# Two-layer gated cross-attention and experts: second attention in steps of two sequences, token groups of 10 and 6

## The diff under test

Group 0 has 10 sequences (27 blocks), group 1 has 6 (19 blocks); TURN, the step of A after which group 0 is routed, goes from 8 to 10. C takes chunks of four tiles (two sequences): the mask goes into PSUM by one product over four tiles, each score product has 128 columns (its own 64 keys and 64 of the next sequence that nobody reads), one transpose turns the weights of two tiles, and values are kept on both halves of the partitions so that a step's value products use 64 rows each from either half. The first group is combined at one pair of tiles per block from block 30 on, its third layer norm is computed inside B, and POOL normalises its tiles; the logits of its tiles are made on PE right after the last step of C, ahead of the six other sequences' last layer norm.

```diff
-TURN = BG
+TURN = 10
+GT = (TPB * TURN, T - TPB * TURN)
+NBS = tuple(2 * n * P // SW + E - 1 for n in GT)
...
 # SyncE
-            sp.wait_ge(s["b_sc0"], 16 * 2 * TG)
+            sp.wait_ge(s["b_sc0"], 16 * 2 * GT[0])
...
 # GpSimd
+            scatter(0, range(0, GT[0]))
+            scatter(1, range(GT[0], T))
+            gather(0)
+            pool.wait_ge(s["ln3_in"], 1)
+            normed_again(range(0, GT[0] // CT), 3, "c_z")
+            gather(1)
+            pool.wait_ge(s["ln4_in"], 1)
+            normed_again(range(0, GT[0] // CT), 4, "p_z")
...
 # ScalarE, in B
+            last = NBS[0] + 3 + GT[0] // 2
+            with act.Fori(0, last, 2) as n:
...
+            layer_rstd(3, 4, slice(0, GT[0]))
+            act.preload_act_table(ACT.Silu)
+            for n in range(last, NALL - 2, 2):
...
 # ScalarE, from C on
+            c_group(range(0, GT[0] // CT))
+            layer_rstd(3, 5, slice(GT[0], T))
+            layer_rstd(4, 6, slice(0, GT[0]))
             act.preload_act_table(ACT.Exp)
+            c_group(range(GT[0] // CT, CHUNKS))
+            for c in range(0, GT[0] // CT):
+                d_route_evac(c)
+            layer_rstd(4, 7, slice(GT[0], T))
...
 # TensorE
+            def c_scores(c):
+                u = c % 2
+                pe.wait_ge(s["c_zt"], c + 1)
+                wait(pe, s["c_exp"], c - 1)
+                mm(big[u][:, 0:CW].rearrange("p (t k s) -> p t k s", t=CT, k=2)[:, :, 0, :], ident[:, :],
+                   cell[:, CT * c:CT * c + CT, :], start=True, stop=False, skip_group_check=True)
+                for t in range(CT):
+                    b = TPB * c + t // TPB
+                    ins = mm(big[u][:, t * P:(t + 1) * P], zt_c[:, u, t * P:(t + 1) * P], k1[:, b:b + 2, :],
+                             start=False, stop=True, skip_group_check=True)
+                ins.then_inc(s["c_s"], 1)
...
+            def c_group(chunks):
+                for c in chunks:
+                    c_weights(c)
+                    if c + 1 in chunks:
+                        c_scores(c + 1)
+                    c_values(c)
+                    if c + 2 in chunks:
+                        c_tz(c + 2)
...
+            for c in range(0, GT[0] // CT):
+                d_route(c, ("p_z", c + 1))
+            for c in range(GT[0] // CT, CHUNKS):
+                d_route(c, ("r_z", c + 1 + CHUNKS - GT[0] // CT))
+            d_logits(CHUNKS - 1)
...
 # VectorE
+            for n in range(NBS[0] + 3, NALL):
+                t = 2 * (n - NBS[0] - 3)
+                if t == GT[0]:
+                    layer_norm(3, 4, slice(0, GT[0]))
+                    dve.sem_inc(s["ln3_in"], 1)
                 y_out(n, n % DEEP)
+                if t < GT[0]:
+                    combine(t)
...
+            for c in range(mid):
+                if c + 1 < mid:
+                    c_max(c + 1)
+                c_add(c)
+                if c < len(pairs):
+                    combine(pairs[c])
+            for t in pairs[mid:]:
+                combine(t)
+            layer_norm(3, 5, slice(GT[0], T))
+            for c in range(mid, CHUNKS):
+                normalize(3, CT * c, CT, "c_z", z_all[:, CT * c:CT * c + CT, :])
+            layer_norm(4, 6, slice(0, GT[0]))
+            dve.sem_inc(s["ln4_in"], 1)
```

More of the change, by code:

```diff
@@ L44 @@
 CW = CT * P
[L45 to L48, removed]
+TURN = 10
+GT = (TPB * TURN, T - TPB * TURN)
+G0 = (0, GT[0])
+GR = len(GT)
+TG = max(GT)
+BG = B // 2
 SW = 256
-NB = 2 * TG * P // SW + E - 1
-ROWS = NB * SW
+NBS = tuple(2 * n * P // SW + E - 1 for n in GT)
+NB = max(NBS)
+NB0 = (0, NBS[0])
+NALL = sum(NBS)
 DEEP = 4
@@ L163, in build @@
         ot = sb("ot", [P, N])
[L165 to L171, removed]
+        k1 = sb("k1", [P, B + 1, S])
+        v1 = sb("v1", [P, B, D])
+        nm1 = sb("nm1", [P, 2, CT])
+        e1 = sb("e1", [P, 2, CT, S])
+        sum1 = sb("sum1", [P, 2, CT])
+        inv1 = sb("inv1", [P, 2, CT])
+        pt1 = sb("pt1", [P, 2 * P])
         lg = sb("lg", [P, T, E])
@@ L180, in build @@
         hot16 = sb("hot16", [P, T, E], BF16)
-        tot = sb("tot", [P, E, TG])
-        cum = sb("cum", [P, E, TG])
+        tot = sb("tot", [P, E * TG])
+        cum = sb("cum", [P, E * TG])
         ranks = sb("ranks", [P, TG, E])
@@ L274, in nth @@
             return 16 // DEEP * (n - r) + 16
-        slots_in = [nc.dram_tensor(f"slots_in{g}", (ROWS, D), F32, kind="Internal").ap() for g in range(GR)]
-        slots_out = [nc.dram_tensor(f"slots_out{g}", (ROWS, D), F32, kind="Internal").ap() for g in range(GR)]
+        slots_in = [nc.dram_tensor(f"slots_in{g}", (NBS[g] * SW, D), F32, kind="Internal").ap() for g in range(GR)]
+        slots_out = [nc.dram_tensor(f"slots_out{g}", (NBS[g] * SW, D), F32, kind="Internal").ap() for g in range(GR)]
         def block_rows(tables, g, n):
             rows = tables[g].rearrange("(n t p) d -> p n t d", p=P, t=SW // P)
-            return rows[:, bass.ds(n - NB * g, 1), :, :].squeeze(1)
+            return rows[:, bass.ds(n - NB0[g], 1), :, :].squeeze(1)
         LOADS = {"ld_ctx": 1, "ld_kv": 2, "ld_const": 2, "ld_keys": 2, "ld_q": 5, "ld_v": 1, "ld_rest": 4, "ld_c": 4,
@@ L329, in _ @@
             sp.wait_ge(s["pool_setup"], 1)
-            for rows in slots_in:
+            for g, rows in enumerate(slots_in):
                 sp.dma_start(rows.rearrange("(p r) d -> p r d", p=P),
-                             zero_e[:, 0:D].unsqueeze(1).broadcast_to([P, ROWS // P, D])).then_inc(s["xs_clear"], 16)
+                             zero_e[:, 0:D].unsqueeze(1).broadcast_to([P, NBS[g] * SW // P, D])).then_inc(s["xs_clear"], 16)
             sp.wait_ge(s["b_pos"], 1)
@@ L356, in _ @@
             sp.dma_start(token_no[:, :], a["token_no"]).then_inc(s["ld_e1"], 16)
-            with sp.Fori(DEEP, NB - DEEP + 1 - NB % DEEP, DEEP) as n:
+            rest = NBS[0] % DEEP
+            with sp.Fori(DEEP, NBS[0] - rest - DEEP + 1, DEEP) as n:
                 for i in range(DEEP):
                     block_load(0, n + i, i, store_g=0)
-            for n in range(NB - NB % DEEP, NB):
+            for n in range(NBS[0] - rest, NBS[0]):
                 block_load(0, n, n % DEEP, store_g=0)
             sp.wait_ge(s["b_pos"], 2)
-            sp.wait_ge(s["b_sc1"], 16 * 2 * TG)
-            for n in range(NB, NB + DEEP):
+            sp.wait_ge(s["b_sc1"], 16 * 2 * GT[1])
+            for n in range(NBS[0], NBS[0] + DEEP):
                 block_load(1, n, n % DEEP, store_g=0)
-            rest = (NB - DEEP) % DEEP
-            with sp.Fori(NB + DEEP, 2 * NB - rest - DEEP + 1, DEEP) as n:
+            rest = (NBS[1] - DEEP) % DEEP
+            with sp.Fori(NBS[0] + DEEP, NALL - rest - DEEP + 1, DEEP) as n:
                 for i in range(DEEP):
-                    block_load(1, n + i, (NB + i) % DEEP, store_g=1)
-            for n in range(2 * NB - rest, 2 * NB):
+                    block_load(1, n + i, (NBS[0] + i) % DEEP, store_g=1)
+            for n in range(NALL - rest, NALL):
                 block_load(1, n, n % DEEP, store_g=1)
-            for n in range(2 * NB - DEEP, 2 * NB):
+            for n in range(NALL - DEEP, NALL):
                 block_store(1, n, n % DEEP)
@@ L407, in normed @@
                     pool.wait_ge(s["ln1_in"], 1)
[L408 to L413, removed]
+                for t in range(TPB * c, TPB * c + TPB):
+                    ins = pool.tensor_scalar(z_all[:, t, :], x[:, t, :], rstd[:, 0, t:t + 1], shift[:, 0, t:t + 1],
+                                             ALU.mult, ALU.add)
                 ins.then_inc(s["a_z"], 1)
@@ L429, in scatter, with normed_again, gather, masks @@
                                                 in_=z_all[:, t, :], in_offset=None).then_inc(s[f"b_sc{g}"], 16)
+            def normed_again(chunks, n, done):
+                for c in chunks:
+                    for t in range(CT * c, CT * c + CT):
+                        ins = pool.tensor_scalar(z_all[:, t, :], x[:, t, :], rstd[:, 1 - n % 2, t:t + 1],
+                                                 shift[:, 1 - n % 2, t:t + 1], ALU.mult, ALU.add)
+                    ins.then_inc(s[done], 1)
+            def gather(g):
+                tiles0 = G0[g]
+                for n in range(NB0[g] + NBS[g] - DEEP, NB0[g] + NBS[g]):
+                    pool.wait_ge(kept[n % DEEP], nth(n, n % DEEP))
+                for m in range(2 * tiles0, 2 * (tiles0 + GT[g])):
+                    k, t = m % 4 // 2, m // 4 * 2 + m % 2
+                    if m >= RING:
+                        pool.wait_ge(s["b_add"], m - RING + 1)
+                    pool.indirect_dma_start(out=yg[:, m % RING, :], out_offset=None, in_=slots_out[g],
+                                            in_offset=bass.IndirectOffsetOnAxis(ap=pos[:, k, t:t + 1], axis=0))\
+                        .then_inc(gathered[m % RING], 16)
+            def masks():
+                loaded(pool, "ld_mask")
```

(233 more changed lines are left out.)

156 lines of the change are left out of this document (68 added, 88 removed).

## The computation

```python
x = x + tanh(g_xattn[0]) * L0_xattn(layernorm(x), ctx, mask)      # 16 heads of 8
x = x + tanh(g_ffn[0])   * L0_ffn(layernorm(x))                   # 8 experts, top 2 of each token
x = x + tanh(g_xattn[1]) * L1_xattn(layernorm(x), ctx)            # one head of 128
x = x + tanh(g_ffn[1])   * L1_ffn(layernorm(x))                   # 8 experts, each takes 64 tokens of a sequence

def L0_ffn(h):
    scores, idx = top_k(h @ Wg.T, 2); scores = softmax(scores)
    out = einsum('enf,efd->ned', silu(einsum('nd,edf->enf', h, W1)), W2)
    return sum(scores[:, :, None] * take_along_axis(out, idx[:, :, None], axis=1), axis=1)

def L1_xattn(query, ctx):
    k = ctx @ W_k.T + b_k
    p = softmax(query @ k.T + log(cell_mask) + log(seq_mask))
    return (p @ ctx) @ W_o.T + b_o

def L1_ffn(x):
    probs = softmax(x @ gate_w)                  # over 8 experts
    g, m = top_k(probs.T, 64)                    # tokens of each expert and sequence
    return scatter_add(m, g * (gelu(x[m] @ w1) @ w2)).astype(bfloat16)
```

## Baseline

| quantity | before |
|---|---|
| device time, median of 3 | 707.36 us (702.05 to 707.82) |
| profiled execution: its time / its span | 707.25 us / 705.4 us |
| PE busy | 578.4 us (82%) |
| DVE, ACT, POOL busy | 331.9, 248.5, 210.1 us (47%, 35%, 30%) |
| mean granted clock of TensorE | 0.837 of full speed |

### Profiler output for the unedited kernel

One profiled execution on the slowest core, in us unless ns is written; L12 is line 12 of the kernel. 1 busy time (PEld: TensorE's weight loads), 2 busy tenths in 40 slices (PEclk: granted clock), 3 DMA queues, 4 the chain that ended last, 5 costly groups with the idle time before them and its releaser, 6 DMA issues.

```text
span 705.4 us, 10869 instructions
## 1 busy us (share of the span) xinstructions
PE 578.4 (82%) x3650; PEld 418.5 (59%) x3650; DVE 331.9 (47%) x999; ACT 248.5 (35%) x441; POOL 210.1 (30%) x230
## 2 busy tenths in 40 slices
PE   4178886588679899999999783997548999999997
PEld 2034443444358799999999662776423444455576
DVE  5737766576656011102322475556476333233356
ACT  0245452444332333333333332333126444433311
POOL 2599850067811770024540574000000000000000
PEclk9559998589967999999999655555559999999999
DMA  7950000011471886778885121000000000000001
GB/s 206 263 162 1 2 1 1 0 42 54 137 286 53 268 252 221 218 221 232 255 251 159 48 54 33 1 0 1 0 0 1 0 0 1 1 15 16 15 23 53
DMA packets 60807, 62.58 MB, mean 89 GB/s; under 512 B 6242, under 2 KB 52322, under 8 KB 60514
## 3 DMA queue, kind: packets, MB, share of 16 engines
q1 hardware_dynamic: 56674, 53.71, 25.2%
q0 software_dynamic: 4096, 8.40, 4.0%
HBM read 43.74 MB, written 18.35 MB: 88 GB/s over the span
## 4 chain that ended last, share of the span: by engine, by line
PE 71%; DVE 17%; issue 3%; ACT 3%; DMA 2%; POOL 1%; SPq 1%; DVEq 1%; POOLq 0%; ACTq 0%
PE bank L898 11%; PE big L888 10%; PE big L871 8%; PE bank L1034 8%; PE low L1054 4%; DVE inv L1195 4%; PE bank L838 3%; PE big L749 3%; PE low L696 3%; PE bank L768 2%; PE bank L772 2%; PE bank L710 2%; PE bank L958 2%; PE bank L779 2%; PE low L1019 2%
## 5 line engine op out<-in xcount | busy, mean ns | idle before, releaser
L464 POOL DMA_INDIRECT area_k<-slots_out,pos x64 | 61.4, 960 | 105.9 <-DMA slots_out<-area_w 70.9
L898 PE MATMUL bank<-area_w,area_h 128*128 128x128 f32 x736 | 91.2, 279 | 0.0
L888 PE MATMUL big<-area_w 128*128 128x256 f32 x368 | 90.0, 390 | 0.0
L428 POOL DMA_INDIRECT slots_in<-area_z,pos x64 | 61.6, 962 | 94.3 <-DVE pos L1293 75.4
L898 PEld LDWEIGHTS bank<-area_w,area_h 128*128 128x128 f32 x736 | 87.5, 195 | 0.1
L563 ACT ACTIVATE area_h<-big 128x1024 f32<-128x1024 f32 x46 | 47.1, 1024 | 112.0 <-PE big L888 112.0
L1307 DVE COPY area_w<-bank 128x256 f32<-128x256 f32 x46 | 19.4, 424 | 130.9 <-PE bank L898 130.9
L888 PEld LDWEIGHTS big<-area_w 128*128 128x128 f32 x368 | 68.9, 197 | 7.9
L1034 PE MATMUL bank<-area_h,w_down 128*128 128x512 f32 x128 | 58.0, 596 | 0.0
L554 ACT ACTIVATE area_h<-big 128x512 f32<-128x512 f32 x64 | 38.2, 597 | 49.7 <-PE big L871 49.7
L1190 DVE TENSOR_REDUCE neg_max<-low 128x16 bf16<-128x1024 f32 x32 | 39.3, 1227 | 29.3 <-PE low L725 29.3
(11 more groups left out here) (207 smaller groups left out, 989.9 us busy)
## 6 DMA issues: line engine op xcount, KB each, us to landing
area_w<-in_w SPq DMA_DIRECT2D x46, 512.0 KB, 3.7
slots_in<-zero_e SPq DMA_DIRECT2D x2, 2944.0 KB, 18.0
area_w<-slots_in SPq DMA_DIRECT2D x46, 128.0 KB, 3.6
slots_out<-area_w SPq DMA_DIRECT2D x46, 128.0 KB, 3.6
x<-in_x SPq DMA_DIRECT2D x8, 256.0 KB, 5.1
w_up<-in_w_up SPq DMA_DIRECT2D x1, 2048.0 KB, 8.2
w_down<-in_w_down SPq DMA_DIRECT2D x1, 2048.0 KB, 12.0
out<-x SPq DMA_DIRECT2D x16, 128.0 KB, 1.8
```

The lines of the kernel that those rows point to most:

```text
L428: pool.indirect_dma_start(out=slots_in[g], out_offset=bass.IndirectOffsetOnAxis(ap=pos[:, k, t:t + 1], axis=0), in_=z_all[:, t, :], in_off ...
L464: pool.indirect_dma_start(out=yg[:, m % RING, :], out_offset=None, in_=slots_out[g], in_offset=bass.IndirectOffsetOnAxis(ap=pos[:, k, t:t ...
L888: ins = mm(big[u][:, f * SW:(f + 1) * SW], wb[:, r, f * P:(f + 1) * P], xt[:, u, :], start=True, stop=True)
L898: ins = mm(bank[2 + u][:, t * D:(t + 1) * D], hid0[:, u, f, t * P:(t + 1) * P], wb[:, r, F + f * D:F + (f + 1) * D], start=(f == 0), stop= ...
```

## On the chip

Change in run time: +1.5%.

The changed kernel takes 714.84 us (median; 714.25 to 717.6) against 706.19 us before: a ratio of 1.0147, 95% interval 1.0101 to 1.0193. It is slower, by 9 us (medians) to 10 us (ratio).

The account below looks back on a forecast made before the run. The prediction took POOL's scatters to bound the kernel before B, PE in B, and gathers, then half-clock PE, layer norm and logits in C. It summed 707 + 11 + 8 - 24 = 702 us, range 688 to 716.

Parts of the forecast that it names:

- +11 before B: Before B: 40 scatters take 50 us, first up product 14 us late, shorter routing returns 3; net +11 us.
- +8 in B: In B: four gathers need 5 us against 3.8 a block; ScalarE's early layer norm waits; net +8 us.
- -24 behind it: After B: fewer gathers -10, fewer sequences left in C -10, earlier logits -4; net -24 us.
- The shorter second routing: Behind the first up product: routing 12 tiles instead of 16 returns 3 us.
- Eight gathers fewer, -10 us: After B: 24 gathers instead of 32, -10 us.
- Shorter C and earlier logits, -14 us: After B: six sequences left instead of ten, -10 us; first group's logits start without the layer norm, -4.
- The logits stay at half clock: In the logits: PE expected to stay at half clock, as in the 20 us stretch before.
- The slower case that I named: Whole kernel: both stalls in full (+14, +12), C's restart eats half its gain (-17): 716 us; chance of slower 0.20.

## Looking back

### Why the kernel is slower, and where the prediction went wrong

The rewritten second attention, with the earlier norm and logits that go with it, does what it should: with groups of 8 and 8 kept, the adds slowed to one pair of tiles in two blocks and the first group's norm moved to block 42, the kernel takes 695.9 us, a ratio of 0.9881 to the one before. Two things built beside it cost more than it brings. The larger is the pace at which the first group's rows are added inside B, together with the layer norm put right behind the last of them: TensorE stands still for 11.6 us there, because a copy that it needs is queued on ScalarE behind that norm, and the norm waits for the gathered rows. Slowing the adds to three pairs in four blocks, and moving the norm to block 44 with them, took the changed kernel from 714.8 to 702.5 us (ratio 1.0147 to 0.9958). That is the main cause of the measured outcome. The other is the split into 10 and 6 sequences: undone alone it gave 708.9 us, undone with the slow adds 695.9 instead of 702.5, so it costs 6 to 7 us either way.

I predicted 702 us, no change beyond 1%, as +11 before B, +8 in B and -24 behind it (and yet gave the largest chance, 0.45, to a gain of over 1%). All three terms had the right sign and mechanism; both losses were put at half of what they are, and the gain at -24 where it is -29.9.

- *The scatters become the bound before B, +11 us.* The mechanism was right, the size was +23. I had the first scatter at 161 us, it came at 167. Of these 6 us, 4.2 come from POOL's mask additions, which the change moved from behind the first scatters to beside DVE's layer norm (2.21 and 2.33 us for two operations of 0.18); with them held back the kernel took 711.7 us. The prediction gave that move no time. From the fortieth scatter to the first up product I allowed one block load and some 2 us; it took 9.9 us (216.6 to 226.4): the scatter lands, the load follows, then transposes, copies and products in turn. The shorter second routing was 2.3 us ahead at the fifth block's up products but, after waits for block loads, only 0.4 us ahead at the ninth; 3 were foretold.
- *Four gathers at 1.26 us a block are too slow for blocks of 3.8 us, and ScalarE's layer norm waits for them, +8 us.* The chain is as foretold, link for link; the size is not. B grew by 16.6 us, and slower adds gave 14.0 of them back. The ten pairs did fall some 10 us behind, as foretold: the last rows are added at 404.4 us, and at one pair in each block of 3.74 us from the first at 359.6 us on it would have been some 394 (an estimate from these two starts). What failed is the step from there to +8, which lets a part of the delay vanish before it reaches TensorE, without a row that shows such slack. There is none: ScalarE's wait holds the copy that the up products two blocks on need, so PE's hole (11.6 us) is nearly the whole wait (12.2 us). With the norm alone moved to block 44 the kernel took 707.6 us; the rest against the slower adds, 4 to 6 us, goes with the adds' pace, and some 3 us of it are waits for DVE's late copies. Another 2 to 3 us of B's growth remain in every run of the new kernel (189.5 us at best against 187.3): C's first scores stand ahead of the last down products (2.7 us in the change), and with the norm at block 44 TensorE also waits 2.4 us there for tiles that POOL normalises.
- *Eight gathers fewer, -10 us.* Right: from the end of B to the last rows landed it is 34.6 us, from 44.6.
- *Shorter C and earlier logits, -14 us.* It is -20 (67.2 to 47.3 us from the last gathered rows to the logits). I had a step of two sequences at 6 us; successive value products start at 481.2, 485.7 and 488.5 us. TensorE's granted clock there is 0.70 of full speed instead of the 0.50 foretold; how much of the gain is the clock and how much the shorter step, no run shows.
- *The logits stay at half clock.* Right: 0.50 over their 21 us.

The step that failed is the sizing of the losses, and with it the sign: +11 and +8 in the sum, +23.1 and +16.6 in the profiled executions. The slower case that I named, both stalls in full at +14 and +12 and a gain of only 17, came close to the time (716 us) by luck: the losses were larger still, and so was the gain. Its chance was put at 0.20: a wait that the change creates on an engine's queue should have been taken in full unless a row showed the slack to cover it.

### What to carry to other kernels

When work is moved under a stage that is bound by another engine, compare its pace, unit by unit, with that stage's pace: four gathers of 1.25 us in a block of 3.7 us fall behind with every block, however much idle time POOL has over the stage. Put nothing that waits for the end of such a chain into the queue of an engine which the bound engine needs for each unit; if it must be there, put it as late as its user allows. And when groups are made unequal to shorten the work behind a stage, count what the larger first group adds in front of it: here 15.2 us were won behind B and 22.5 lost ahead of it.

### What the runs showed of the hardware

DVE additions of 128x20 that take 0.18 us took 2.21 and 2.33 us while POOL ran additions of 2.4 us each, and ended within 0.1 us of the end of a POOL addition; the DVE addition just before them, which has one operand in PSUM, took its usual 1.22 us beside POOL. The Trainium skill, page "SBUF — State Buffer", says in its section "Who interferes with whom" that a DVE instruction with two SBUF inputs contends with a GpSimd instruction that reads SBUF, and in its section "Summary: rules for kernel authors" that the one which comes second is blocked until the other is finished. The trace agrees (2.21 us against 0.18).

Indirect DMAs of 128 rows are issued every 1.26 us as scatters and every 1.25 us as gathers in every run here, the gathers inside B as beside C. The rows of the last gather inside B were added 4.8 us after its issue (399.29 and 404.07 us), those of the last one beside C 2.5 us after (462.49 and 464.97 us).

TensorE's granted clock stood at 0.50 in the second part of C before, the lower of its two levels (1.2 GHz), and at 0.82 and 0.70 in the first and second part of C after, part of each at the upper one (2.4 GHz); with groups of 8 and 8 and slower adds the two parts show 0.61 and 0.71. What sets it wasn't tried.
